# Reciprocal roots on VectorE and paced row transfers in a one-core attention and expert kernel

## The chip, the core and the metric

The kernel runs on one core of a Trainium2 chip. The metric is the device time of one execution in microseconds. The engines are TensorE (PE), VectorE (DVE), ScalarE (ACT), GpSimd (POOL) and SyncE (SP). Each works through its own instructions in a fixed order, and they meet through semaphores. SP issues the plain DMAs. POOL issues the DMAs whose rows are chosen by an index computed on the chip.

## What is computed

Sixteen samples of 128 channels and 1024 tokens go through a linear attention block and a mixture of eight experts with the two best experts per token. Three places need a reciprocal square root per token: the norm ahead of the attention (r1), the norm of its output (rms), and the norm ahead of the experts (r2).

```python
x = x + attention(_ln_c(x))        # rmsnorm, qkv, softmax of q over channels and of k over tokens,
                                   # context = k v^T, out = context q, W_out, rmsnorm
t = _to_tokens(x)
h = _ln_t(t)                       # norm per token
probs = softmax(h @ gate_w + gate_b)
top2_vals, top2_idx = top_k(probs, 2)
for w1, bb1, w2, bb2, we in experts:
    acc += we[:, None] * (gelu(h @ w1 + bb1) @ w2 + bb2)
x = _from_tokens(t + acc, x)
```

## The kernel before

**Stages.** The attention of a sample (`attention(n, g)`, one function on each of PE, ACT, DVE) turns the input to tokens, makes q, k, v per tile of 128 tokens, the context, and the attention's output, adds the input, and norms each token. The gate picks two experts per token, and `find_rows` computes where each token's row goes. POOL's `send(n, i)` scatters the rows into `rows_in` in DRAM, sorted by expert: 16 sends per sample, one for each tile and choice. Two samples make a group. For a group there are 23 blocks of 256 rows, each of one expert. A block is loaded by SP (`load_block`), transposed, run through two products (`turn_block`, `up`, `down` on PE, with `take_xt` and `gelu` on ACT between them), taken out of PSUM with the bias by DVE (`take_y`, L932) and stored to `rows_out`. PE has one PSUM bank for block outputs, `y_ps`. POOL's `fetch(n, i)` gathers the rows back, 16 per sample. ACT weighs them (`weigh`, L581), DVE adds them (`add_rows`, L941 and L942), PE turns them (`join`), ACT takes them out, SP stores them.

**Order.** The order on each engine is written out by hand in units. Every step has a slot, `PE_SLOT`, `ACT_SLOT`, `DVE_SLOT` or `POOL_SLOT`, counted from the sample's start; samples start 42 units apart (the first three 25, the fourth 33.5). Each engine walks through the units (`ticks()`) and issues what has its slot there, behind waits on semaphores. A unit is no fixed time: an engine runs as early as its order and its waits allow. Blocks of a group are spread over 84 units. Sends have 1.25 units each from slot 91, fetches 1.25 units each in the gaps between sends, 280 units after the start of their sample. ACT weighs a tile 4 units after its second fetch.

**Roots.** POOL computes them in `power(n, g)` as a power with exponent -0.5 on 128x8 values: r1 at slot 8.25 (L463), rms at slot 51 in two steps (L467 adds a small number, L469 takes the root), r2 at slot 64.25 (L473). They lie in the same queue as sends and fetches. r1 waits for DVE's `stats1` (L804 to L812), rms for ACT's squares (L562), r2 for `stats2` (L814 to L823). ACT scales q, k, v by r1 as it takes them out of PSUM (L539), DVE's norms use rms (L753), its logits (L781) and normed rows (L794) use r2.

Of the kernel before, what the change touches and what calls it, by code (L numbers as in the profile page):

```python
# [5 lines left out]
ALU = mybir.AluOpType  # L6
# [59 lines left out]
UP, DOWN = 5.25, 10.5  # L66
XT, GELU, TAKE_Y = 1, 1.5, 1.5
BLOCK_AFTER, FETCH_AFTER, FETCH_PHASE = 3, 13, 28
SCALE, ADD, JOIN = 4, 6, 8.25


def at(n, slot):

    return START[n] + round(4 * PACE[n] * slot) / 4

# [55 lines left out]

def uses_before(q, r):

    return (q - r + RING - 1) // RING


def build(nc, x, w_qkv, w_out, b_out, g_norm, g_out, gate_w, gate_b, w1, b1, w2, b2, out):
# [7 lines left out]
    with ExitStack() as ctx:  # L145
# [18 lines left out]
        minus_half = sb("minus_half", [P, TILES])  # L164
        rms_eps = sb("rms_eps", [P, TILES])
# [33 lines left out]
        st1 = sb("st1", [P, 5, TILES])  # L199
        r1 = sb("r1", [P, TILES])  # L200
# [17 lines left out]
        ss = sb("ss", [P, 2, TILES])  # L218
        r_rms = sb("r_rms", [P, TILES])
# [3 lines left out]
        r2 = sb("r2", [P, TILES])  # L223
        xf_tok = sb("xf_tok", [P, XF_RING, TILES, CH])
# [41 lines left out]
        s_st1, s_r1 = sem("stats1_step"), sem("r1_done")  # L266
# [13 lines left out]
        s_rms, s_y, s_x1 = sem("rms_step"), sem("normed_out"), sem("x1_done")  # L280
        s_st2, s_r2, s_xf = sem("stats2_step"), sem("r2_done"), sem("xf_done")
# [844 lines left out]
```

## Time and profile before

| what | value |
|---|---|
| median of three runs | 936.89 us (933.63 to 937.54) |
| the profiled execution | 935.34 us, its span 933.6 us |
| PE busy, mean granted clock | 73%, 0.868 of 2.4 GHz |
| POOL, DVE, ACT busy | 65%, 57%, 56% |

Busy shares are averages over the whole span. A stage with no blocks yet (to 134 us), a stage with sends but hardly any fetches (to some 264 us), a steady stage with both, and a last stage with blocks and fetches alone follow one another. Issue time of a POOL transfer (0.30 us ahead of each) is not counted as busy.

### The profile page before, as it was taken

The page shows a single profiled execution, that of the slowest core. Times are in us where ns is not written, and L with a number is a line of the kernel's source. Part 1 is how long each engine was busy: PE and PEld are TensorE (multiplying, and loading weights), DVE is VectorE, ACT ScalarE, POOL GpSimd, SP SyncE. Part 2 cuts the span into 40 slices and gives each one's busy share as a digit, 9 for nine tenths or more (in the row PEclk, how much of TensorE's full clock was granted, in tenths as well). Part 3 has the DMA queues.
Part 4 walks back from the last instruction along what each step waited for, and adds up shares of the span by engine and source line. Part 5 has one row for each costly group of instructions (what it writes and reads, how often), then busy time and mean ns, then how long its engine had stood idle before and what let it go on. Part 6 is the DMA issues. An engine that isn't in the chain of part 4 may idle for free.

```text
span 933.6 us, 15264 instructions
## 1 busy us (share of the span) xinstructions
PE 680.6 (73%) x3979; PEld 573.7 (61%) x3979; DVE 536.5 (57%) x1839; ACT 519.1 (56%) x1382; POOL 603.6 (65%) x602
## 2 busy tenths in 40 slices
PE   4464628888978797888887796979788867778700
PEld 2342527677767685777675776758576756667600
DVE  3586964757568564766666756757486555122211
ACT  1433315756656674758576675657474836356632
POOL 1107677071676777687877787677767777777274
PEclk9877758999979899898989797989998998899955
DMA  7301236566657767566767676766756687879522
GB/s 173 107 23 31 90 99 198 160 212 209 204 177 223 220 190 246 167 210 199 225 201 236 186 229 195 213 204 184 257 169 190 204 256 222 247 221 311 200 76 67
DMA packets 120862, 173.44 MB, mean 186 GB/s; under 512 B 20792, under 2 KB 82888, under 8 KB 120776
## 3 DMA queue, kind: packets, MB, share of 16 engines
q1 hardware_dynamic: 103352, 138.65, 48.1%
q0 software_dynamic: 16384, 33.59, 12.1%
q8 instruction: 34, 0.56, 0.3%
q14 instruction: 52, 0.43, 0.2%
q10 hardware_dynamic: 1040, 0.21, 0.1%
HBM read 112.86 MB, written 62.14 MB: 187 GB/s over the span
## 4 chain that ended last, share of the span: by engine, by line
POOL 28%; PE 24%; DVE 13%; issue 12%; DMA 9%; ACT 8%; SPq 4%; POOLq 0%; DVEq 0%; ACTq 0%
POOL rows_in L484 14%; POOL y_rows L498 7%; PE ab L993 6%; PE y_ps L1058 5%; PE h_ps L1048 5%; DMA y_rows<-rows_out,row_back 5%; PE ab L981 3%; DMA rows_out<-yb 3%; POOL r L473 2%; POOL r_rms L469 2%; PE ab L968 2%; POOL r L463 2%; DVE bn L687 2%; ACT L544 2%; ACT qkv L548 2%
## 5 line engine op out<-in xcount | busy, mean ns | idle before, releaser
L484 POOL DMA_INDIRECT rows_in<-xf_tok,row_of x256 | 263.8, 1030 | 144.6 <-issue 72.7
L498 POOL DMA_INDIRECT y_rows<-rows_out,row_back x256 | 251.7, 983 | 93.9 <-issue 77.5
L1058 PE MATMUL y_ps<-wb,hid 128*128 128x128 f32 x1472 | 214.8, 293 | 77.7 <-DVE yb L932 61.7
L1058 PEld LDWEIGHTS y_ps<-wb,hid 128*128 128x128 f32 x1472 | 202.7, 206 | 104.7 <-issue 50.5
L1048 PE MATMUL h_ps<-xt,wb 128*128 128x256 f32 x736 | 210.8, 413 | 0.0
L594 ACT ACTIVATE hid<-h_ps,wb 128x256 f32<-128x256 f32 x368 | 159.3, 480 | 61.4 <-PE h_ps L1048 61.2
L932 DVE TENSOR_TENSOR yb<-y_ps,wb 128x256 f32<-128x256 f32 x184 | 77.1, 419 | 154.1 <-PE y_ps L1058 153.8
L1048 PEld LDWEIGHTS h_ps<-xt,wb 128*128 128x128 f32 x736 | 142.6, 212 | 21.3
L588 ACT ACTIVATE xt<-t_ps 128x256 f32<-128x256 f32 x184 | 71.7, 390 | 116.7 <-PE t_ps L1039 116.6
L581 ACT ACTIVATE y_rows<-y_rows,share 128x128 f32<-128x128 f32 x256 | 89.4, 408 | 69.7 <-DMA y_rows<-rows_out,row_back 69.7
L539 ACT ACTIVATE qkv<-ab,r 128x392 f32<-128x392 f32 x128 | 74.7, 589 | 84.1 <-PE ab L981 61.8
L981 PE MATMUL ab<-wqkv_t,x_sb 128*128 128x392 f32 x256 | 106.3, 531 | 16.4 <-DVE gate_f L756 14.3
L1039 PE MATMUL t_ps<-ident,xb 128*128 128x128 f32 x368 | 77.1, 294 | 27.0 <-DMA xb<-rows_in 24.3
L993 PE MATMUL ab<-qkv 128*128 128x129 f32 x256 | 55.1, 401 | 32.1 <-ACT qkv L548 32.1
L993 PEld LDWEIGHTS ab<-qkv 128*128 128x128 f32 x256 | 51.0, 305 | 35.4 <-ACT qkv L548 35.3
L1039 PEld LDWEIGHTS t_ps<-ident,xb 128*128 128x128 f32 x368 | 49.2, 151 | 38.0 <-DMA xb<-rows_in 30.8
L981 PEld LDWEIGHTS ab<-wqkv_t,x_sb 128*128 128x128 f32 x256 | 48.2, 207 | 37.7 <-DVE gate_f L756 17.3
L463 POOL TENSOR_TENSOR r<-st,minus_half 128x8 f32<-128x8 f32 x16 | 26.8, 1673 | 67.6 <-DVE st L812 67.4
L968 PE MATMUL ab<-ident,x_tok 128*128 128x128 f32 x128 | 23.1, 310 | 47.7 <-DVE x_tok L942 47.6
L941 DVE TENSOR_TENSOR x_tok<-x_tok,y_rows 128x512 f32<-128x512 f32 x32 | 22.1, 691 | 49.8 <-ACT y_rows L581 49.7
L968 PEld LDWEIGHTS ab<-ident,x_tok 128*128 128x128 f32 x128 | 16.3, 157 | 54.5 <-DVE x_tok L942 54.0
L753 DVE SCALAR_TENSOR_TENSOR x_tok<-ab,r_rms,g_out_bc 128x128 f32<-128x128 f32 x128 | 37.2, 343 | 13.9 <-POOL r_rms L469 13.8
(165 smaller groups left out, 926.3 us busy)
## 6 DMA issues: line engine op xcount, KB each, us to landing
wb<-experts SPq DMA_DIRECT2D x184, 321.0 KB, 4.1
xb<-rows_in SPq DMA_DIRECT2D x184, 128.0 KB
rows_out<-yb SPq DMA_DIRECT2D x184, 128.0 KB
rows_in<-zeros SPq DMA_DIRECT2D x78, 128.0 KB, 2.2
x_sb<-in_x_dram SPq DMA_DIRECT2D x16, 512.0 KB, 3.9
out_dram<-out_sb SPq DMA_DIRECT2D x32, 256.0 KB, 2.5
rows_in<-xf_tok,row_of POOLq DMA_INDIRECT x256
y_rows<-rows_out,row_back POOLq DMA_INDIRECT x256, 3.1
```

What stands on the lines that cost most here:

```text
L484: pool.indirect_dma_start(out=rows_in[group_of(n) % 2], out_offset=bass.IndirectOffsetOnAxis(ap=row_of[:, n % X1_RING, k, t:t + 1], axis=0 ...
L498: pool.indirect_dma_start(out=y_rows[:, r, k, :], out_offset=None, in_=rows_out[p % OUT_BUFS][0:BLOCKS[p] * ROWS, :], in_offset=bass.Indir ...
L539: act.activation(qkv[:, t, 0:QKV], ab[:, BANK_OF[f"Q{t}"], 0:QKV], ACT.Copy, scale=r1[:, t:t + 1]).then_inc(s_qkv, 1)
L581: act.activation(y_rows[:, r, i, :], y_rows[:, r, i, :], ACT.Copy, scale=share[:, n % X1_RING, i, t:t + 1]).then_inc(s_scaled, 1)
L588: act.activation(xt[:, q % 2, :], t_ps[:, 0:ROWS], ACT.Copy).then_inc(s_xt, 1)
L594: act.activation(hid[:, q % 2, k, :], h_ps[:, q % 2, k * ROWS:(k + 1) * ROWS], ACT.Gelu, bias=wb[:, q % RING, B1_COL + k:B1_COL + k + 1]). ...
L932: dve.tensor_tensor(yb[:, q % RING, :, :], y_ps[:, 0:ROWS].rearrange("p (s c) -> p s c", c=CH), wb[:, q % RING, B2_COL:B2_COL + CH].unsque ...
L981: pe.matmul(claim(n, f"Q{t}")[:, 0:QKV], x_sb[:, n % 2, t * P:(t + 1) * P], wqkv_t[:, :], start=True, stop=True).then_inc(s_qkv_mm, 1)
L993: last = pe.matmul(bank[:, 0:P + 1], qkv[:, t, K_COL:V_COL], qkv[:, t, V_COL:QKV + 1], start=t == 0, stop=t == TILES - 1)
L1039: last = pe.transpose(t_ps[:, i * P:(i + 1) * P], xb[:, r, i, :], ident[:, :])
L1048: last = pe.matmul(h_ps[:, q % 2, k * ROWS:(k + 1) * ROWS], wb[:, r, k * P:(k + 1) * P], xt[:, q % 2, :], start=True, stop=True)
L1058: last = pe.matmul(y_ps[:, i * P:(i + 1) * P], hid[:, q % 2, k, i * P:(i + 1) * P], wb[:, r, HIDDEN + k * CH:HIDDEN + (k + 1) * CH], start ...
```

## The change

- `power` on POOL is removed, with its two constant tiles and their memsets. A root becomes ten dependent operations on DVE: `guess` (five: a shift and a subtraction on the bit pattern, then a first correction) and `improve` (five: a second correction).
- `root_guess(n)` and `root_end(n)` take the root of the next sample's r1 and this sample's rms together, on 128x16 values, at slots 50.5 and 51.25; one more operation adds the small number. The first r1 has its own run (`root_first`). r2 gets its ten operations at 61.25 and 61.5.
- ACT's scaling of q, k, v and its squares now wait for `s_root`, which counts the steps of these operations.
- `in_step(g)` is called ahead of every send and fetch: POOL waits until all blocks are taken out (`s_yb`) whose `take_y` slot lies at least four units before the slot of the transfer.
- About forty slots move by 0.25 to 3.25 units; sends start at 92 instead of 91, a group's blocks and fetches about one unit later, `take_y` 0.25 units later.

```diff
-ACT_SLOT = {"x_tok0": 1, "x_tok1": 3.75, "qkv": 15.75, "exp_q": 34, "exp_k": 34.25, "q_ch0": 40.75, "ctx_t": 41.75,
-            "q_ch1": 42.25, "square0": 46.75, "square1": 48.5, "square2": 49, "exp": 76.5}
-DVE_SLOT = {"bn1_0": 4.75, "bn1_1": 5.75, "stats1": 5.75, "inverse": 11.5, "gx": 24.25, "k_part": 24, "q_max": 26.75,
-            "q_shift": 28, "k_max": 29, "k_shift": 31.5, "q_sum": 36, "q_norm": 36.75, "ctx": 39.75, "mix": 45.5,
-            "norm0": 54, "norm1": 55, "norm2": 56, "x1": 58, "bn2_0": 59.5, "bn2_1": 60.75, "stats2": 62.25,
-            "logits": 67, "scores": 72.25, "xf0": 77.75, "xf1": 79.25, "pick": 83, "place": 87.5, "table": 89}
-POOL_SLOT = {"r1": 8.25, "rms": 51, "r2": 64.25, "send": 91}
+ACT_SLOT = {"x_tok0": 1.5, "x_tok1": 3.25, "qkv": 15.75, "exp_q": 34, "exp_k": 34.75, "q_ch0": 41, "ctx_t": 42,
+            "q_ch1": 42.5, "square0": 47, "square1": 48.25, "square2": 49, "exp": 76.5}
+DVE_SLOT = {"bn1_0": 3, "bn1_1": 5, "stats1": 7, "inverse": 11.5, "gx": 26.5, "k_part": 27.25, "q_max": 28.75,
+            "q_shift": 30, "k_max": 29.5, "k_shift": 31.5, "q_sum": 36, "q_norm": 39.75, "ctx": 40, "mix": 44.5, "root_first": 7.5, "root_a": 50.5, "root_b": 51.25,
+            "norm0": 54.5, "norm1": 55, "norm2": 56, "x1": 58, "bn2_0": 59.5, "bn2_1": 59.75, "stats2": 61, "root2_a": 61.25, "root2_b": 61.5,
+            "logits": 67.5, "scores": 72.75, "xf0": 78, "xf1": 78.75, "pick": 82.5, "place": 87.25, "table": 88.75}
+POOL_SLOT = {"send": 92}
+AHEAD = 4
...
+def root_slot(n, part):
+
+    if n < 0:
+        return at(0, DVE_SLOT["root_first"])
+    own = at(n, DVE_SLOT[f"root_{part}"])
+    return own if n == BATCH - 1 else max(own, at(n + 1, DVE_SLOT["stats1"]) + 0.25)
...
-            def power(n, g):
-                if g == at(n, POOL_SLOT["r1"]):
-                    wait(pool, s_qkv, n * TILES)
-                    pool.wait_ge(s_st1, n * ST1 + ST1)
-                    pool.tensor_tensor(r1[:, :], st1[:, 4, :], minus_half[:, :], ALU.pow).then_inc(s_r1, 1)
-                if g == at(n, POOL_SLOT["rms"]):
-                    wait(pool, s_y, n * 3)
-                    pool.wait_ge(s_ss, (n + 1) * TILES)
-                    pool.tensor_tensor(ss[:, 1, :], ss[:, 0, :], rms_eps[:, :], ALU.add).then_inc(s_rms, 1)
-                    pool.wait_ge(s_rms, n * 2 + 1)
-                    pool.tensor_tensor(r_rms[:, :], ss[:, 1, :], minus_half[:, :], ALU.pow).then_inc(s_rms, 1)
-                if g == at(n, POOL_SLOT["r2"]):
-                    wait(pool, s_xf, n * 2)
-                    pool.wait_ge(s_st2, n * ST2 + ST2)
-                    pool.tensor_tensor(r2[:, :], st2[:, 3, :], minus_half[:, :], ALU.pow).then_inc(s_r2, 1)
...
+            def in_step(g):
+
+                wait(pool, s_yb, sum(BLOCK_SLOT[q] + DOWN + TAKE_Y + AHEAD <= g for q in range(ALL_BLOCKS)))
...
-                    power(n, g)
                     for i in range(2 * TILES):
                         if g == at(n, POOL_SLOT["send"]) + SEND_STEP * i:
+                            in_step(g)
                             send(n, i)
                         if g == FETCH_SLOT[n][i]:
+                            in_step(g)
                             fetch(n, i)
...
-                        act.wait_ge(s_r1, n + 1)
+                        act.wait_ge(s_root, roots(n))
...
+            def guess(v, y, t, step, base):
+
+                then(dve.tensor_scalar(t.bitcast(I32), v.bitcast(I32), 1, None, ALU.logical_shift_right), step, base + 1)
+                then(dve.tensor_scalar(y.bitcast(I32), t.bitcast(I32), -1.0, HALF_EXP, ALU.mult, ALU.add), step, base + 2)
+                then(dve.tensor_tensor(t, y, y, ALU.mult), step, base + 3)
+                then(dve.scalar_tensor_tensor(out=t, in0=t, scalar=-NEWTON[1], in1=v, op0=ALU.mult, op1=ALU.mult),
+                     step, base + 4)
+                dve.scalar_tensor_tensor(out=y, in0=t, scalar=NEWTON[0], in1=y, op0=ALU.add, op1=ALU.mult).then_inc(step, 1)
+
+            def improve(v, y, t, u, out, step, base):
+
+                then(dve.tensor_tensor(t, y, y, ALU.mult), step, base + 6)
+                then(dve.tensor_tensor(t, t, v, ALU.mult), step, base + 7)
+                then(dve.tensor_scalar(u, t, 0.375, -1.25, ALU.mult, ALU.add), step, base + 8)
+                then(dve.tensor_tensor(u, u, t, ALU.mult), step, base + 9)
+                dve.scalar_tensor_tensor(out=out, in0=u, scalar=1.875, in1=y, op0=ALU.add, op1=ALU.mult).then_inc(step, 1)
...
+            def root_guess(n):
+                k = root_rows(n)
+                if n < BATCH - 1:
+                    dve.wait_ge(s_st1, (n + 2) * ST1)
+                dve.wait_ge(s_ss, (n + 1) * TILES)
+                then(dve.tensor_scalar(spread[:, 1, :], ss[:, :], RMS_EPS, None, ALU.add), s_root, roots(n) + 1)
+                guess(spread[:, k, :], root_y[:, k, :], root_t[:, 0, k, :], s_root, roots(n) + 1)
+
+            def root_end(n):
+                k = root_rows(n)
+                dve.wait_ge(s_qkv, (n + 1) * TILES)
+                wait(dve, s_inverse, n + 1)
+                wait(dve, s_y, n * 3)
+                dve.wait_ge(s_root, roots(n) + 6)
+                improve(spread[:, k, :], root_y[:, k, :], root_t[:, 0, k, :], root_t[:, 1, k, :], root[:, k, :], s_root,
+                        roots(n) + 1)
```

## Rows read from the trace of the kernel before

**Rows 1.** Page, parts 1 and 4: busy time by engine; shares of the chain.
```profile
PE 680.6 (73%) x3979; PEld 573.7 (61%) x3979; DVE 536.5 (57%) x1839; ACT 519.1 (56%) x1382; POOL 603.6 (65%) x602
...
POOL 28%; PE 24%; DVE 13%; issue 12%; DMA 9%; ACT 8%; SPq 4%; POOLq 0%; DVEq 0%; ACTq 0%
```
**Rows 2.** Groups by line, POOL: busy us, mean ns, idle before and its releasers.
```profile
L484 POOL DMA_INDIRECT rows_in<-xf_tok,row_of x256 | 263.8, 1030 | 144.6 <-issue 72.7 <-DVE row_of L877 69.5 <-DMA rows_out<-yb 2.1
L498 POOL DMA_INDIRECT y_rows<-rows_out,row_back x256 | 251.7, 983 | 93.9 <-issue 77.5 <-DMA rows_out<-yb 16.1 <-PE t_ps L1039 0.3
L469 POOL TENSOR_TENSOR r_rms<-ss,minus_half 128x8 f32<-128x8 f32 x16 | 28.7, 1793 | 1.3
L473 POOL TENSOR_TENSOR r<-st,minus_half 128x8 f32<-128x8 f32 x16 | 27.2, 1700 | 7.0 <-DVE st L823 6.6
L463 POOL TENSOR_TENSOR r<-st,minus_half 128x8 f32<-128x8 f32 x16 | 26.8, 1673 | 67.6 <-DVE st L812 67.4
```
**Rows 3.** Windows: length, then busy us of PE, PEld, DVE, ACT, POOL; clock.
```profile
153.65:199.31 45.66, 35.72 (x209) 30.61 (x210) 30.44 (x111) 26.35 (x60) 17.17 (x16) 0.89 0.54 162
199.31:240.68 41.37, 37.32 (x248) 31.40 (x248) 28.53 (x100) 27.84 (x76) 15.09 (x14) 1.00 0.72 218
240.68:695.16 454.48, 373.23 (x2234) 320.66 (x2233) 298.13 (x1020) 290.13 (x781) 340.72 (x325) 0.89 0.68 207
...
695.16:812.24 117.08, 87.55 (x529) 75.05 (x529) 56.83 (x192) 63.23 (x164) 90.92 (x90) 0.91 0.72 220
812.24:881.20 68.96, 57.60 (x361) 50.83 (x362) 17.07 (x35) 41.57 (x117) 42.70 (x44) 0.94 0.81 261
```
**Rows 4.** Timeline of POOL, steady stage: start us, length us, instruction, [idle before].
```profile
460.63 1.74 POOL L473 TENSOR_TENSOR r<-st,minus_half 128x8 f32<-128x8 f32 x1
...
493.72 1.68 POOL L463 TENSOR_TENSOR r<-st,minus_half 128x8 f32<-128x8 f32 x1 [4.30 <-DVE st L812]
...
500.53 1.95 POOL L484 DMA_INDIRECT rows_in<-xf_tok,row_of  x1 [0.30 <-issue]
502.79 0.96 POOL L484 DMA_INDIRECT rows_in<-xf_tok,row_of  x1 [0.30 <-issue]
```
**Rows 5.** Chain of work, windows 200 to 245 and 405 to 515 us.
```profile
199.31 1.39 POOL r L463
...
204.25 0.05 DVE x_tok L753
...
467.97 3.94 DMA y_rows<-rows_out,row_back
...
476.35 3.67 PE ab L993 x16
```
**Rows 6.** Timeline of DVE around the second statistics of a sample.
```profile
500.43 1.22 DVE L764 TENSOR_TENSOR x_tok<-x_tok 128x1024 f32<-128x1024 f32 x1
...
503.69 0.17 DVE L816 TENSOR_TENSOR st<-bn 128x8 f32<-128x8 f32 x1
503.90 0.17 DVE L817 TENSOR_TENSOR st<-bn 128x8 f32<-128x8 f32 x1
...
504.66 0.17 DVE L823 TENSOR_TENSOR st<-st 128x8 f32<-128x8 f32 x1
```
**Rows 7.** Timeline of POOL, last stage.
```profile
884.15 0.95 POOL L498 DMA_INDIRECT y_rows<-rows_out,row_back  x1 [16.10 <-DMA rows_out<-yb]
...
923.21 0.95 POOL L498 DMA_INDIRECT y_rows<-rows_out,row_back  x1 [0.30 <-issue]
```
**Rows 8.** Waits, 240.68 to 696.84 us: total us, times, longest.
```profile
DVE yb L932 <- PE y_ps L1058: 60.4, 42, 3.1
...
DVE q_stat L727 <- ACT qkv L544: 33.1, 9, 4.5
...
POOL r L463 <- DVE st L812: 26.4, 9, 4.4
...
DVE gate_f L781 <- POOL r L473: 16.5, 9, 3.3
```

More of the change, by code:

```diff
@@ L63 @@
+POOL_SLOT = {"send": 92}
 SEND_STEP = FETCH_STEP = 1.25
+AHEAD = 4
 LOAD_X = -12
 UP, DOWN = 5.25, 10.5
-XT, GELU, TAKE_Y = 1, 1.5, 1.5
-BLOCK_AFTER, FETCH_AFTER, FETCH_PHASE = 3, 13, 28
-SCALE, ADD, JOIN = 4, 6, 8.25
+XT, GELU, TAKE_Y = 1, 1.5, 1.75
+BLOCK_AFTER, FETCH_AFTER, FETCH_PHASE = 4, 13, 29
+SCALE, ADD, JOIN = 4, 6, 7.5
+HALF_EXP = 1595932665.0
+NEWTON = (0.703952253 * 2.38924456, 0.703952253)
 def at(n, slot):
     return START[n] + round(4 * PACE[n] * slot) / 4
+def root_slot(n, part):
[3 more added lines that the diff above has]
+    return own if n == BATCH - 1 else max(own, at(n + 1, DVE_SLOT["stats1"]) + 0.25)
@@ L129, in wait, with roots @@
         eng.wait_ge(sem, value)
+def roots(n):
+    return 0 if n < 0 else 10 + 11 * n
 def uses_before(q, r):
@@ L198, in build @@
         bn1 = sb("bn1", [P, TILES, 6])
-        st1 = sb("st1", [P, 5, TILES])
-        r1 = sb("r1", [P, TILES])
+        st1 = sb("st1", [P, 4, TILES])
+        spread = sb("spread", [P, 2, TILES])
+        root = sb("root", [P, 2, TILES])
+        root_y = sb("root_y", [P, 2, TILES])
+        root_t = sb("root_t", [P, 2, 2, TILES])
         inverse = sb("inverse", [P, TILES])
@@ L223, in build @@
         r2 = sb("r2", [P, TILES])
+        root2_y = sb("root2_y", [P, TILES])
+        root2_t = sb("root2_t", [P, 2, TILES])
         xf_tok = sb("xf_tok", [P, XF_RING, TILES, CH])
@@ L539, in attention @@
                     act.activation(qkv[:, t, 0:QKV], ab[:, BANK_OF[f"Q{t}"], 0:QKV], ACT.Copy,
-                                   scale=r1[:, t:t + 1]).then_inc(s_qkv, 1)
+                                   scale=root[:, 0, t:t + 1]).then_inc(s_qkv, 1)
                 if g == at(n, ACT_SLOT["exp_q"]):
@@ L558, in attention @@
                     if h == 0:
-                        wait(act, s_rms, n * 2)
+                        act.wait_ge(s_root, roots(n))
                     act.wait_ge(s_fin, n * 3 + h + 1)
@@ L684, in attention @@
                     if h == 0:
-                        wait(dve, s_r1, n)
+                        wait(dve, s_root, roots(n - 1))
                     for t in range(h * HT, (h + 1) * HT):
@@ L691, in attention @@
                     dve.wait_ge(s_st1, n * ST1 + 1)
+                    wait(dve, s_inverse, n)
                     stats1(n * ST1)
+                if n == 0 and g == root_slot(-1, "a"):
+                    root_first()
+                if g == root_slot(n, "a"):
+                    root_guess(n)
+                if g == root_slot(n, "b"):
+                    root_end(n)
                 if g == at(n, DVE_SLOT["inverse"]):
-                    dve.wait_ge(s_r1, n + 1)
-                    dve.tensor_tensor(inverse[:, :], st1[:, 4, :], r1[:, :], ALU.mult).then_inc(s_inverse, 1)
+                    dve.wait_ge(s_root, roots(n))
+                    dve.tensor_tensor(inverse[:, :], spread[:, 0, :], root[:, 0, :], ALU.mult).then_inc(s_inverse, 1)
                 if g == at(n, DVE_SLOT["gx"]):
@@ L747, in attention @@
                     if h == 0:
-                        dve.wait_ge(s_rms, n * 2 + 2)
+                        dve.wait_ge(s_root, roots(n + 1))
                         wait(dve, s_join, (n - X1_RING + 1) * 2)
@@ L754, in attention @@
                             out=x1_tok[:, n % X1_RING, t, :], in0=bank[:, k * WIDE:k * WIDE + P],
-                            scalar=r_rms[:, t:t + 1], in1=g_out_bc[:, :], op0=ALU.mult, op1=ALU.mult)
+                            scalar=root[:, 1, t:t + 1], in1=g_out_bc[:, :], op0=ALU.mult, op1=ALU.mult)
                     dve.tensor_tensor(
@@ L758, in attention @@
                         bank[:, 0:count * WIDE].rearrange("p (t c) -> p t c", c=WIDE)[:, :, P:WIDE],
-                        r_rms[:, tiles[0]:tiles[0] + count].unsqueeze(2).broadcast_to((P, count, EXPERTS)),
+                        root[:, 1, tiles[0]:tiles[0] + count].unsqueeze(2).broadcast_to((P, count, EXPERTS)),
                         ALU.mult).then_inc(s_y, 1)
@@ L767, in attention @@
                         dve.wait_ge(s_x1, n + 1)
-                        wait(dve, s_r2, n)
+                        wait(dve, s_r2, n * ROOT)
                     for t in range(h * HT, (h + 1) * HT):
@@ L775, in attention @@
                     stats2(n * ST2)
+                if g == at(n, DVE_SLOT["root2_a"]):
+                    wait(dve, s_xf, n * 2)
+                    dve.wait_ge(s_st2, (n + 1) * ST2)
+                    guess(st2[:, 3, :], root2_y[:, :], root2_t[:, 0, :], s_r2, n * ROOT)
+                if g == at(n, DVE_SLOT["root2_b"]):
+                    dve.wait_ge(s_r2, n * ROOT + 5)
+                    improve(st2[:, 3, :], root2_y[:, :], root2_t[:, 0, :], root2_t[:, 1, :], r2[:, :], s_r2, n * ROOT)
                 if g == at(n, DVE_SLOT["logits"]):
@@ L789, in attention @@
                     if h == 0:
-                        dve.wait_ge(s_r2, n + 1)
+                        dve.wait_ge(s_r2, (n + 1) * ROOT)
                         if n >= XF_RING:
@@ new lines, in root_rows, with root_first @@
+            def root_rows(n):
+                return slice(1, 2) if n == BATCH - 1 else slice(0, 2)
+            def root_first():
+                dve.wait_ge(s_st1, ST1)
+                k = slice(0, 1)
+                guess(spread[:, k, :], root_y[:, k, :], root_t[:, 0, k, :], s_root, 0)
+                dve.wait_ge(s_root, 5)
+                improve(spread[:, k, :], root_y[:, k, :], root_t[:, 0, k, :], root_t[:, 1, k, :], root[:, k, :], s_root, 0)
+            def root_guess(n):
[5 more added lines that the diff above has]
+                guess(spread[:, k, :], root_y[:, k, :], root_t[:, 0, k, :], s_root, roots(n) + 1)
```

29 lines of the change are left out of this document (12 added, 17 removed).

## The prediction

> **What bounds the kernel now.** I read the page's busy shares and its chain of work first. No engine is above 73%, and POOL holds the largest share of the chain that ended last, 28% [rows 1]. POOL is an engine of DMA issues here, so the next view is its groups by line: 256 sends (L484) and 256 fetches (L498), about 1.0 us each with 0.30 us of issue idle before each one, and three groups of 16 power operations of 1.7 to 1.8 us [rows 2]. Per sample that is (263.8 + 251.7 + 72.7 + 77.5)/16 = 41.6 us of transfers and (28.7 + 27.2 + 26.8)/16 = 5.2 us of roots, 46.8 us in all.
>
> The windows cut at the first root of a sample say against what that stands [rows 3]. With sends alone in POOL's queue, one sample took 45.7 and the next 41.4 us. Once fetches are in it as well, nine samples took 454.5 us, 50.5 each, and POOL's 46.8 us are 93% of that. PE had 373.2/9 = 41.5 us of work, at a granted clock of 0.89, and DVE 298.1/9 = 33.1 us.
>
> POOL's timeline shows the missing 7% and the harm [rows 4]. r2 of a sample (460.63) stands between sends of the sample before. r1 (493.72) makes POOL wait 4.3 us for DVE's statistics, with 14 ready sends queued behind it; nine such waits make 26.4 us in the stretch, 2.9 per sample [rows 8]. The chain then goes on from a fetch: its DMA from 467.97, ACT's weighing, the exponentials, the context products at 476.35 [rows 5], and so to the next statistics for which POOL waits. So in the steady stage the wait that ends last is a place in POOL's order: sends, a root, a fetch.
>
> At the end POOL decides again, but in another way: it idles 16.1 us until the last block is stored (884.15), then issues 32 fetches up to 923.21 [rows 7]. No root is in there.
>
> **The change part by part.**
> *Roots leave POOL.* 5.2 us per sample go, and so does the wait for the statistics (2.9 us). POOL's floor becomes 41.6 us per sample.
>
> *Roots on DVE.* A root has 10 operations. r1 of sample n+1 and the output norm's root of sample n share one run of 11 on 16 columns, and r2 has 10 on 8. That is 21 per sample, each waiting for the one before. The nearest rows are the seven operations of the second statistics, dependent and 8 columns wide: from 503.69 to the start of the seventh at 504.66, six steps, with two of them back to back [rows 6]. A dependent step is 0.21 us (503.69 to 503.90). 21 x 0.207 = 4.35 us per sample; bounds 21 x 0.17 = 3.6 and 21 x 0.25 = 5.3, since the columns double in half of them. DVE's load becomes 33.1 + 4.35 = 37.5 us per sample.
>
> On the path it takes the place of POOL's roots. In the sample without fetches the chain runs from r1 at 199.31 through POOL until DVE's first norm at 204.25, 4.9 us [rows 5]; the 11 operations take 11 x 0.207 = 2.3. So this loop would go from 41.4 to 38.7 us. r2 costs 2.1 us in DVE's line, where DVE now waits for it (16.5 us in nine samples, 1.8 each [rows 8]): nothing on balance.
>
> *r1 joined to the root of the sample before.* r1 now waits for the squares of the sample before. POOL already had the two next to each other in its line, and ACT's evictions that use r1 stand 6.5 units behind it. I cost it at nothing. If that cover is gone, DVE waits for ACT's squares at slot 50.5 rather than at 54, 3.5 units, about 3.7 us, with block outputs queued behind it and PE waiting for those.
>
> *The first four samples.* Roots are on the path there, and DVE is given 4 x 4.35 = 17 us more against 4 x 5.2 = 21 us that POOL loses. The bounds are +17 and -21 if only one of the two counts; they nearly cancel, so I take 0 and keep 6 us either way.
>
> *Each transfer waits for block outputs.* On POOL only sends and fetches are queued behind this wait. Three steps wait for those: the first block load of a group on SP, ACT's weighing, and the normed rows of two samples later on DVE. A sample has 32 transfers at 1.25 units, 40 of 42 units, so time lost is hardly won back. The nearest row is the wait that goes, 2.9 us per sample [rows 8]: 0 to 2.9. I take the middle, inside the coupling below.
> At the end the fetches of sample 13 are held back to the last group's blocks. The last 16 may start about six blocks from the end, which at 68.96/23 = 3.0 us per block [rows 3] is 18 us, and the store follows. 16 fetches take 20 us. Then come the 32. I add 2 us; bounds -5 (loads less disturbed by early fetches) and +20 (one batch exposed).
>
> *About forty moved slots.* Most move by a unit or two beside neighbours on the same engine. The largest moves are the key maximum on DVE (24 to 27.25), behind the evictions it waited for, and the query norm (36.75 to 39.75), further from the exponential. Their waits are small against the two above: 0, with 2 us per sample either way. Two memsets at the start are 0.1 us each and hidden.
>
> **What is late next.** Three engines now lie close: POOL 41.6, PE 37.3 us of work in a 41.4 us sample at full granted clock [rows 3], and DVE 37.5. PE ran that sample 90% busy, and POOL is at 93% now. With POOL at the same 93%, 41.6/0.93 = 44.7; the loop and PE lie below it. I take 44.5 us per sample, so 2.9 us of waits stay.
>
> *The sum*, against the profiled execution: span 933.6 us, 935.34 with what lies around it, which is 1.55 below the median.
> - Eleven samples, from the fifth r1 to the last: 45.66 + 41.37 + 454.48 = 541.5 us before, 11 x 44.5 = 489.5 after: -52.
> - From the last r1 to the first block of the last group, 117.1 us before: one more sample at 44.5 for 49.2, and two roots (3.4 us) out of the queue of the last sends: -8.
> - The last group's 23 blocks and the 32 fetches: +2, taken as +3 with the store.
> Span 876.6, profiled execution 878.3, median 880.
>
> **A rule against the change.** One transfer of 0.96 us took 1.95 at 500.53 [rows 4], just as DVE began an addition of two operands in SBUF of 1.22 us (500.43 [rows 6]). So DVE's operations can hold up POOL's transfers. During the short dependent operations that follow (503.69 to 504.66) the transfer at 502.79 took 0.96 [rows 4], unstretched; I charge nothing for them.
> The Trainium skill, page "SBUF — State Buffer", section "Who interferes with whom", says that a DVE instruction with two SBUF inputs contends with a GpSimd instruction that reads SBUF, and the loser is blocked for the whole instruction. The stretched transfer agrees with it; whether short operations matter is what the sum and this rule see differently.
>
> **The rivals.**
> (A) Short operations stall POOL. 14 of the 21 read two SBUF operands; 14 x 0.17 = 2.4 us per sample, POOL's floor 44.0, at 0.93 some 47 per sample, 11 x 2.5 = 27 us more than forecast: 907. For it: the 1.95 us transfer. Against it: the unstretched one beside short operations. That is the mechanism by which the page's rule would cost time.
> (B) DVE becomes the bound. DVE idles (454.5 - 298.1)/9 = 17.4 us per sample. Take off the waits for r2 (1.8) and for the exponential (33.1/9 = 3.7), which the chain leads back to a fetch [rows 5, 8]; 11.9 stay, and with 37.5 the sample is 49.4: 9 x 1.1 = 10 us and 5 at the end off, 922.
> (C) Slower. DVE waits 60.4/9 = 6.7 us per sample for PE's block outputs [rows 8], and PE, with one output buffer, for DVE. If roots in DVE's order push evictions back as much as they take POOL's waits away, all idle but the 1.8 stays: 37.5 + 15.6 = 53.1 per sample, 9 x 2.6 = +23: 960. It decides from 13 us of remaining idle per sample on.
> (D) POOL runs at its floor: 42 us per sample, 11 x 2.5 = 27 less: 852.
> (E) The change does not free POOL: the new waits hold it as long as roots did (5 us per sample). About 936.
>
> **How the numbers follow.** Forecast 0.53, A 0.11, B 0.13, C 0.11, D 0.07, E 0.05. Faster by over 0.5% (about what a measurement of this kernel can tell from no change): 0.84; within: 0.05; slower: 0.11. The range leaves out C, E and some of D: 850 to 924.
>
> **What would show it.** POOL's groups without roots; POOL's sends no longer broken by waits for the statistics; 43 to 46 us between the same DVE step of neighbouring samples; PE's granted clock at or above 0.9; the last 32 fetches still some 40 us. It would be wrong if DVE's idle before block outputs grows, if POOL's idle before transfers, now 0.30 us, becomes microseconds behind block outputs, or if transfers grow past 1.1 us on average.

## The result and the profile after

The changed kernel takes 858.48 us (median of 10 runs, 855.19 to 863.70) against 936.64 us for the kernel before (median of 10), a ratio of 0.9167 with a 95% interval of 0.9143 to 0.9191. It is faster by 78 us; 880 had been predicted, with a range of 850 to 924. The profiled execution below took 852.47 us, 6 us less than its own median, and its span is 850.7 us.

The page of the changed kernel, parts 1 and 4, against [rows 1]:

```profile
PE 635.7 (75%) x3979; PEld 529.6 (62%) x3979; DVE 590.3 (69%) x2185; ACT 518.6 (61%) x1382; POOL 515.5 (61%) x536
...
PE 27%; DVE 26%; issue 11%; POOL 11%; DMA 9%; ACT 8%; SPq 5%; POOLq 0%; DVEq 0%; ACTq 0%
```

POOL lost 88 us of work and fell from 28% to 11% of the chain; DVE gained 54 us and rose from 13% to 26%. POOL's groups of the changed kernel, against [rows 2], hold transfers and some set-up at the start; no root is left. The transfers take as long as before (258.4 + 254.7 = 513.1 us, before 515.5):

```profile
L486 POOL DMA_INDIRECT rows_in<-xf_tok,row_of x256 | 258.4, 1009 | 220.2 <-DVE row_of L943 86.1 <-DVE yb L998 67.4 <-issue 65.8
L504 POOL DMA_INDIRECT y_rows<-rows_out,row_back x256 | 254.7, 995 | 104.8 <-issue 65.3 <-DVE yb L998 38.7 <-PE t_ps L1105 0.6
```

To compare stages in all kernels I cut at one DVE step of a sample, the first operation of the key maximum (`k_fold`, L719 after the change). The windows hold nine samples of the steady stage, the seventh to the sixteenth; columns as in [rows 3]. The kernel before:

```profile
256.94:710.97 454.03, 372.90 (x2234) 320.44 (x2234) 299.17 (x1022) 289.31 (x779) 340.67 (x323) 0.89 0.68 208
```

The changed kernel, same view:

```profile
242.98:630.89 387.91, 336.50 (x2229) 283.69 (x2228) 327.02 (x1211) 288.00 (x778) 294.20 (x290) 0.99 0.80 244
```

A sample falls from 50.4 to 43.1 us. The same cut gives the whole ledger of the two profiled executions, with the experiment that moves the roots alone (e3, below) beside it:

| stretch, us | before | after | difference | predicted | roots alone, difference |
|---|---|---|---|---|---|
| to the fifth sample's step | 168.6 | 160.8 | -7.8 | 0 | -4.7 |
| eleven samples | 542.3 | 470.1 | -72.2 | -52 | -52.3 |
| the last sample's step to the last send | 94.4 | 83.0 | -11.4 | -8 | -11.2 |
| last send to last fetch | 117.8 | 126.4 | +8.6 | +3 | -1.3 |
| after it | 10.4 | 10.4 | 0 | 0 | 0 |

One number tells most of what follows, the **fill** of POOL's queue: (its busy time + 0.30 us of issue for each of 288 transfers in nine samples) over the length of the window. Before it is (340.7 + 86.4)/454.0 = 94%, after (294.2 + 86.4)/387.9 = 98%. Two waits of the kernel before in its window (total, times, longest):

```profile
DVE yb L932 <- PE y_ps L1058: 56.7, 40, 3.1
...
POOL r L463 <- DVE st L812: 25.0, 8, 4.4
```

The waits of the changed kernel in its window show what is left of idle time on POOL:

```profile
POOL rows_in L486 <- issue: 36.9, 121, 0.3
POOL y_rows L504 <- issue: 35.7, 117, 0.3
DVE yb L998 <- PE y_ps L1124: 33.8, 27, 3.5
...
PE y_ps L1124 <- DVE yb L998: 32.5, 20, 2.7
...
POOL rows_in L486 <- DVE yb L998: 11.4, 23, 1.8
POOL y_rows L504 <- DVE yb L998: 8.7, 25, 0.9
```

Waits for the statistics are gone. 48 transfers now end their wait on a block output (the pacing), 20.1 us, but 0.30 us of each is issue: 20.1 - 48 x 0.30 = 5.7 us are real, 0.6 per sample, the longest 1.8. DVE's idle before block outputs fell from 56.7 us (60.4 in the slightly longer window of [rows 8]) to 33.8.

### The profile page after: what moved, and what is told of

Its sections match the earlier page's. It is cut to its first block, busy times and chain, and to the rows that moved or that the text cites. A ratio compares the mean times of both kernels' runs of the same rounds, so it can differ in the third digit from the quotient of the medians.

```text
span 850.7 us, 15602 instructions
## 1 busy us (share of the span) xinstructions
PE 635.7 (75%) x3979; PEld 529.6 (62%) x3979; DVE 590.3 (69%) x2185; ACT 518.6 (61%) x1382; POOL 515.5 (61%) x536
## 4 chain that ended last, share of the span: by engine, by line
PE 27%; DVE 26%; issue 11%; POOL 11%; DMA 9%; ACT 8%; SPq 5%; POOLq 0%; DVEq 0%; ACTq 0%
POOL y_rows L504 9%; PE y_ps L1124 7%; PE ab L1047 7%; PE h_ps L1114 5%; DMA y_rows<-rows_out,row_back 5%; DMA xb<-rows_in 3%; PE ab L1059 3%; DVE yb L998 2%; SPq L371 2%; POOL rows_in L486 2%; PE t_ps L1105 2%; PE ab L1034 2%; ACT y_rows L588 2%; SPq L360 2%; DVE bn L694 1%
## 5 line engine op out<-in xcount | busy, mean ns | idle before, releaser
L486 POOL DMA_INDIRECT rows_in<-xf_tok,row_of x256 | 258.4, 1009 | 220.2 <-DVE row_of L943 86.1
L504 POOL DMA_INDIRECT y_rows<-rows_out,row_back x256 | 254.7, 995 | 104.8 <-issue 65.3
L1124 PE MATMUL y_ps<-wb,hid 128*128 128x128 f32 x1472 | 203.5, 282 | 60.6 <-DVE yb L998 47.0
L1124 PEld LDWEIGHTS y_ps<-wb,hid 128*128 128x128 f32 x1472 | 190.3, 196 | 91.3 <-ACT hid L601 53.2
L1114 PE MATMUL h_ps<-xt,wb 128*128 128x256 f32 x736 | 195.3, 389 | 0.0
L1114 PEld LDWEIGHTS h_ps<-xt,wb 128*128 128x128 f32 x736 | 132.1, 196 | 20.4
L1047 PE MATMUL ab<-wqkv_t,x_sb 128*128 128x392 f32 x256 | 107.4, 531 | 21.5 <-DVE gate_f L770 16.7
L546 ACT ACTIVATE qkv<-ab,root 128x392 f32<-128x392 f32 x128 | 74.7, 589 | 78.9 <-PE ab L1047 53.5
L1105 PEld LDWEIGHTS t_ps<-ident,xb 128*128 128x128 f32 x368 | 46.4, 145 | 30.0 <-DMA xb<-rows_in 25.7
L1059 PE MATMUL ab<-qkv 128*128 128x129 f32 x256 | 39.7, 318 | 12.8 <-ACT qkv L555 12.8
L1059 PEld LDWEIGHTS ab<-qkv 128*128 128x128 f32 x256 | 36.7, 227 | 17.3 <-ACT qkv L555 17.0
L767 DVE SCALAR_TENSOR_TENSOR x_tok<-ab,root,g_out_bc 128x128 f32<-128x128 f32 x128 | 37.1, 341 | 0.0
L569 ACT ACTIVATE square<-ab 128x128 f32<-128x128 f32 x128 | 34.6, 321 | 1.2 <-PE ab L1081 1.2
```

The source lines that it names most:

```text
L486: pool.indirect_dma_start(out=rows_in[group_of(n) % 2], out_offset=bass.IndirectOffsetOnAxis(ap=row_of[:, n % X1_RING, k, t:t + 1], axis=0 ...
L504: pool.indirect_dma_start(out=y_rows[:, r, k, :], out_offset=None, in_=rows_out[p % OUT_BUFS][0:BLOCKS[p] * ROWS, :], in_offset=bass.Indir ...
L546: act.activation(qkv[:, t, 0:QKV], ab[:, BANK_OF[f"Q{t}"], 0:QKV], ACT.Copy, scale=root[:, 0, t:t + 1]).then_inc(s_qkv, 1)
L1047: pe.matmul(claim(n, f"Q{t}")[:, 0:QKV], x_sb[:, n % 2, t * P:(t + 1) * P], wqkv_t[:, :], start=True, stop=True).then_inc(s_qkv_mm, 1)
L1059: last = pe.matmul(bank[:, 0:P + 1], qkv[:, t, K_COL:V_COL], qkv[:, t, V_COL:QKV + 1], start=t == 0, stop=t == TILES - 1)
L1105: last = pe.transpose(t_ps[:, i * P:(i + 1) * P], xb[:, r, i, :], ident[:, :])
```

## The experiments

Line numbers differ from kernel to kernel. Ratios are to the kernel before, with 95% intervals. Windows hold the same nine samples, cut as above.

**The parts apart: e3, e4, e2, e1.** Taken one after the other, in medians: the roots alone (e3) bring some 70 us, the moved slots on top of them (e1) 16 more, and the pacing, which is all that then separates e1 from the changed kernel, takes 8 back.

e3 has the roots on DVE at the old slots (`root_first` 6.5, second roots at 62.5 and 62.75, right behind the old statistics), without pacing. The diff is against the changed kernel.

```diff
+            "root_first": 6.5, "root_a": 50.5, "root_b": 51.25,
...
-POOL_SLOT = {"send": 92}
+POOL_SLOT = {"send": 91}
...
-                            in_step(g)
                             send(n, i)
...
-                            in_step(g)
                             fetch(n, i)
```

> The kernel before with the roots on VectorE, no pacing and all other slots as before. Theory 1: most of the gain is here, 43 to 46 us per sample in the steady stage, 860 to 890 us. Theory 3 (the moved slots make the gain, with the key maximum behind the evictions and the query norm later): over 910 us. Theory 2: over 910 us as well.

Measured 865.89 us, 0.9232 (0.9179 to 0.9285): some 70 of the 78 us. Its windows:

```profile
252.70:654.00 401.30, 346.32 (x2234) 291.20 (x2234) 330.74 (x1211) 286.63 (x779) 289.46 (x292) 0.97 0.77 237
```

That is 44.6 us per sample, POOL's fill (289.5 + 86.4)/401.3 = 94%, as before. POOL still idles, in another place; its timeline in e3, around the first sends of two samples:

```profile
402.76 0.94 POOL L505 DMA_INDIRECT y_rows<-rows_out,row_back  x1 [0.30 <-issue]
410.69 1.00 POOL L487 DMA_INDIRECT rows_in<-xf_tok,row_of  x1 [6.99 <-issue]
...
588.17 1.00 POOL L487 DMA_INDIRECT rows_in<-xf_tok,row_of  x1 [7.00 <-issue]
```

DVE's timeline in e3, just before the first of the two:

```profile
409.40 0.28 DVE L941 TENSOR_REDUCE row_f<-placed 128x16 f32<-128x128 f32 x1
409.72 0.17 DVE L942 CAST row_of<-row_f 128x16 int32<-128x16 f32 x1
```

The send needs row indices that DVE finishes at 409.89; the code's wait (`s_place`) names them, though the view says "issue". There are seven such waits of 1.0 to 7.0 us in the window, 24.8 us in all. They are as long as r1's waits were before (25.0 us by the same cut).

e4 has all moved slots and nothing else: roots on POOL, no pacing.

```diff
-POOL_SLOT = {"r1": 8.25, "rms": 51, "r2": 64.25, "send": 91}
+POOL_SLOT = {"r1": 8.25, "rms": 51, "r2": 64.25, "send": 92}
...
-BLOCK_AFTER, FETCH_AFTER, FETCH_PHASE = 3, 13, 28
+BLOCK_AFTER, FETCH_AFTER, FETCH_PHASE = 4, 13, 29
```

> The kernel before with the moved slots alone; roots on POOL at their old slots, no pacing. Theory 1: POOL still holds 46.8 us of work per sample, so the steady stage stays at 49.5 to 51.5 us per sample, 925 to 945 us. Theory 3: under 905 us.

Measured 908.87 us, 0.972 (0.9671 to 0.9768). The windows of e4:

```profile
251.70:681.50 429.80, 353.43 (x2239) 298.77 (x2239) 296.10 (x1023) 289.82 (x778) 333.96 (x325) 0.96 0.72 221
```

The waits of e4 in that window (total, times, longest), where POOL waits for the statistics:

```profile
POOL r L463 <- DVE st L812: 9.2, 5, 1.9
```

The time lies between what the two theories had said. The wait for the statistics falls from 25.0 to 9.2 us, the sample to 47.8, the fill rises to (334.0 + 86.4)/429.8 = 98%. So moved slots are worth 27 us of the eleven samples with roots on POOL (542.3 to 515.7, in an execution 5 us below its median), and 15 us with roots on DVE (490.1 in e3, 474.7 in e1, both without pacing). I had costed them at nothing.

e2 is the kernel before with the pacing alone.

```diff
+            def in_step(g):
+                wait(pool, s_yb, sum(BLOCK_SLOT[q] + DOWN + TAKE_Y + AHEAD <= g for q in range(ALL_BLOCKS)))
...
+                            in_step(g)
```

> The kernel before with the wait for block outputs added to sends and fetches; roots stay on POOL, no slot moves. Theory 1: POOL is full already and late against its slots, so the wait is mostly over when POOL comes to it; 930 to 950 us, nothing gained. Theory 2: faster than before by more than 20 us, under 915.

Measured 945.96 us, 1.0109 (1.0082 to 1.0136), 1% slower. The steady sample is as before (50.6 us); from the last send to the last fetch it takes 124.1 us for 117.8.

e1 is the changed kernel without the pacing.

```diff
-                            in_step(g)
                             send(n, i)
...
-                            in_step(g)
                             fetch(n, i)
```

> The changed kernel without the wait of sends and fetches for block outputs; everything else stays. Theory 1 (the roots held POOL's queue: 5.2 us of roots and 2.9 us of waits for statistics per sample): the steady stage stays at 42 to 45 us per sample, and the last fetches start some 5 us earlier, so 850 to 868 us. Theory 2 (the pacing makes the gain, since transfers that run ahead collide with block loads): block loads wait longer, PE's waits for them grow, over 900 us.

Measured 850.25 us, 0.9075 (0.9029 to 0.9120), 8 us less than the changed kernel, whose interval it does not meet. Its windows:

```profile
249.00:638.80 389.80, 340.45 (x2229) 287.80 (x2228) 327.90 (x1211) 288.07 (x779) 300.04 (x292) 0.98 0.79 244
```

43.3 us per sample, fill (300.0 + 86.4)/389.8 = 99%. So pacing gains nothing in the steady stage. Against e3, from which it differs by the moved slots alone, the waits at first sends go from 24.8 to 1.6 us. The nine samples shrink by only 11.5, as the transfers take 1.03 us each in place of 0.99, 10 us more in all; what stretches a transfer is told under rival A below. The two profiled executions are equally long (852.2 us here), as that of the changed kernel lies 6 us below its median; the price stands in the timed runs.

**Where the pacing costs: e5, e8.** e5 paces up to the last send only; e8 is e5 with eight units in place of four, the last two lines below.

```diff
-                wait(pool, s_yb, sum(BLOCK_SLOT[q] + DOWN + TAKE_Y + AHEAD <= g for q in range(ALL_BLOCKS)))
+                wait(pool, s_yb, 0 if g > LAST_SEND else
+                     sum(BLOCK_SLOT[q] + DOWN + TAKE_Y + AHEAD <= g for q in range(ALL_BLOCKS)))
...
-AHEAD = 4
+AHEAD = 8
```

> The changed kernel with the pacing only up to the last send; the fetches behind it run free. If the pacing costs its 8.6 us only in the last stage (from the last send to the last fetch 126.4 us against 117.8), that stage falls to 117 to 120 us, the steady stage stays at 42.5 to 43.2 us per sample, and the time is 846 to 854 us. If the pacing costs in the steady stage as well, the time stays above the kernel without any pacing (850).

> As the kernel with pacing only up to the last send, but transfers may be eight units ahead of the block outputs instead of four. If the pacing holds GpSimd up by its own waits (2.2 us per sample in the steady stage of the changed kernel), those waits shrink and the steady stage falls below 42.5 us per sample, 840 to 848 us. If the waits only show that GpSimd has time to spare, nothing changes: 846 to 854 us.

Measured 851.52 us, 0.9085 (0.9056 to 0.9113), and 850.94 us, 0.909 (0.9051 to 0.9129): both as e1. Their steady samples, still paced, take 43.4 and 43.6 us. So the price of 7 to 8 us lies behind the last send. POOL's timeline of the changed kernel there:

```profile
766.54 0.94 POOL L504 DMA_INDIRECT y_rows<-rows_out,row_back  x1 [0.30 <-issue]
781.15 0.94 POOL L504 DMA_INDIRECT y_rows<-rows_out,row_back  x1 [13.67 <-DVE yb L998]
...
801.24 0.94 POOL L504 DMA_INDIRECT y_rows<-rows_out,row_back  x1 [0.30 <-issue]
...
840.27 0.95 POOL L504 DMA_INDIRECT y_rows<-rows_out,row_back  x1 [0.31 <-issue]
```

DVE's timeline of the changed kernel, the block outputs that release the first and precede the last of these:

```profile
780.45 0.42 DVE L998 TENSOR_TENSOR yb<-y_ps,wb 128x256 f32<-128x256 f32 x1 [1.55 <-PE y_ps L1124]
...
794.50 0.42 DVE L998 TENSOR_TENSOR yb<-y_ps,wb 128x256 f32<-128x256 f32 x1
```

The last held batch starts behind the block output of 780.45, six blocks from the end. Its 16 fetches take 20.1 us, the six blocks only 14.1. So the last 32 fetches start 6.7 us after the last block output (794.50 to 801.24); before the change they did so 3.4 us after it (880.78 to 884.15 [rows 7]), and in e5 3.1. DVE's timeline of the kernel before, the last block output:

```profile
880.78 0.42 DVE L932 TENSOR_TENSOR yb<-y_ps,wb 128x256 f32<-128x256 f32 x1
```

DVE's timeline of e5, the same:

```profile
797.22 0.42 DVE L1002 TENSOR_TENSOR yb<-y_ps,wb 128x256 f32<-128x256 f32 x1
```

POOL's timeline of e5, the first of the last 32 fetches:

```profile
800.35 0.94 POOL L508 DMA_INDIRECT y_rows<-rows_out,row_back  x1 [16.93 <-DMA rows_out<-yb]
```

That is +3.4 of the ledger's +8.6. The other +5.2 lie ahead of it: from the last send to the last block output 80.6 us pass, in e5 76.5, before 75.4. The two last block outputs of the changed kernel come 2.3 and 3.4 us after their predecessors, in e5 1.8 and 2.0; that held fetches beside them slow their loads was not tried.

**What bounds the sample: e6, e7.** e6 is e1 with four operations per sample on POOL (5.2 us), at the old roots' slots and of their kinds, that wait for nothing and that nobody reads.

```diff
+            def idle_power(n, g):
+                some, out = ones[:, 0:TILES], idle_pow[:, n, :, :]
+                if g == at(n, POOL_SLOT["r1"]):
+                    pool.tensor_tensor(out[:, 0, :], some, minus_half[:, :], ALU.pow)
...
+                    idle_power(n, g)
```

> The changed kernel without pacing, with four idle operations per sample put back on GpSimd at the old places of the roots (three powers and an addition on constants); nothing waits for them and they wait for nothing. If the room that the roots took in GpSimd's queue was what they cost (5.2 us per sample), the steady stage rises from 43.3 to 47 to 48.5 us per sample and the time to 890 to 910 us. If it was their place in a line of waits (statistics, root, norm), it stays under 44.5 us per sample and 865 us.

Measured 893.89 us, 0.9537 (0.9499 to 0.9574), 44 us more than e1. The windows of e6:

```profile
245.40:672.80 427.40, 349.48 (x2230) 296.62 (x2229) 327.89 (x1212) 289.68 (x778) 340.82 (x328) 0.95 0.73 222
```

One of its groups of idle operations:

```profile
L488 POOL TENSOR_TENSOR idle_pow<-ones,minus_half 128x8 f32<-128x8 f32 x16 | 27.6, 1726 | 0.3
```

The sample grows by 4.2 us (43.3 to 47.5) for 5.2 us of operations, and the fill is (340.8 + 86.4)/427.4 = 100%. With real roots on POOL at the same slots, which wait and are waited for, it is 47.8 (e4). So at these slots room in POOL's queue is nearly all that a root costs in the steady stage.

e7 is e1 with the twenty root operations of a sample run a second time on DVE into a tile that nobody reads, 4.2 us more per sample at 0.21 us each.

```diff
+            def again_guess(n, i):
+                k = slice(0, 2) if i == 0 else slice(0, 1)
+                base = 20 * n + 10 * i
+                wait(dve, s_twin, base)
+                guess(spread[:, k, :], twin[:, 0, k, :], twin[:, 1, k, :], s_twin, base)
...
+                    again_guess(n, 0)
...
+                    again_improve(n, 0)
```

> The changed kernel without pacing, with each run of the twenty root operations of a sample done a second time on VectorE, on tiles that nobody reads: 4.2 us per sample more for VectorE. If GpSimd's 41.6 us of transfers are the bound now, VectorE has room: under 1.5 us per sample more, 850 to 866 us. If VectorE is as near its limit (84% busy in the steady stage), the sample grows by 3 to 4.2 us: 880 to 900 us.

Measured 893.59 us, 0.9542 (0.9503 to 0.9582), 43 us more than e1. The windows of e7:

```profile
262.00:679.60 417.60, 356.66 (x2229) 301.50 (x2228) 360.85 (x1391) 286.33 (x778) 292.13 (x293) 0.92 0.74 229
```

The longest of its waits on POOL, in the same window:

```profile
POOL rows_in L488 <- issue: 80.4, 144, 6.2
```

46.4 us per sample, 3.1 more for 4.2; 10.5 us more ahead of the fifth sample. POOL's fill falls to 91%: eight first sends idle 3.1 to 6.2 us, as in e3, because the row indices come late from DVE. So DVE is no cheap place for more work: it sets when the indices are there, well before it is full (360.9/417.6 = 86%).

**Shorter roots: e9.** e1 with a second correction of lower order, three operations in place of five.

```diff
-                then(dve.tensor_tensor(t, t, v, ALU.mult), step, base + 7)
-                then(dve.tensor_scalar(u, t, 0.375, -1.25, ALU.mult, ALU.add), step, base + 8)
-                then(dve.tensor_tensor(u, u, t, ALU.mult), step, base + 9)
-                dve.scalar_tensor_tensor(out=out, in0=u, scalar=1.875, in1=y, op0=ALU.add, op1=ALU.mult).then_inc(step, 1)
+                then(dve.scalar_tensor_tensor(out=t, in0=t, scalar=-0.5, in1=v, op0=ALU.mult, op1=ALU.mult),
+                     step, base + 7)
+                dve.scalar_tensor_tensor(out=out, in0=t, scalar=1.5, in1=y, op0=ALU.add, op1=ALU.mult).then_inc(step, 1)
```

> The changed kernel without pacing, each root two operations shorter: the second correction is a plain Newton step of three operations instead of five, so a sample has 17 operations instead of 21, 0.83 us less of VectorE. If VectorE shares the bound with GpSimd at the price that doubling showed (3.1 us per sample for 4.2), the sample falls by 0.5 to 0.8 us and the time to 838 to 846 us. If GpSimd's transfers alone hold the sample now (42.2 of 43.3 us), nothing changes: 847 to 854 us.

Measured 842.42 us, 0.8996 (0.8960 to 0.9032), less than both kernels and 8 us less than e1, whose interval it just touches. The time lies in the first range, but not for its reason: the steady sample falls by 0.2 us only (to 43.1), where POOL's queue is full. 3.5 us fall away ahead of the fifth sample's step and 4 more in the two samples after it.

**Which slots: e10, e11, e12.** e10 is the kernel before with the moved slots of the attention on PE, ACT and DVE alone; e11 with those of sends, blocks and fetches alone; e12 with three of e11's five.

```diff
-POOL_SLOT = {"r1": 8.25, "rms": 51, "r2": 64.25, "send": 91}
+POOL_SLOT = {"r1": 8.25, "rms": 51, "r2": 64.25, "send": 92}
-XT, GELU, TAKE_Y = 1, 1.5, 1.5
-BLOCK_AFTER, FETCH_AFTER, FETCH_PHASE = 3, 13, 28
-SCALE, ADD, JOIN = 4, 6, 8.25
+XT, GELU, TAKE_Y = 1, 1.5, 1.75
+BLOCK_AFTER, FETCH_AFTER, FETCH_PHASE = 4, 13, 29
+SCALE, ADD, JOIN = 4, 6, 7.5
```

> The kernel before with the moved slots of the attention alone (on TensorE, ScalarE and VectorE); sends, blocks, fetches, block outputs and joins at their old slots, roots on GpSimd, no pacing. If the earlier order of the statistics on VectorE shortens GpSimd's wait for them, all of the gain of the moved slots is here: 900 to 915 us, 47 to 48 us per sample. If it is the later sends and blocks, which put fewer transfers ahead of a root, it stays at 930 to 940 us.

> The kernel before with the other moved slots alone: sends, blocks and fetches one unit later, block outputs 0.25 later, joins 0.75 earlier; attention slots, roots and pacing as before. In the kernel before two sends stand ahead of r1 and thirteen ahead of r2; one unit later it is one and twelve. If that makes the steady gain of the moved slots, the sample falls from 50.5 to 48 to 49 us and the time to 910 to 922 us. If the steady gain needs the attention's slots as well, it stays at 50 to 50.5 us, 928 to 940 us.

> As the run with sends, blocks, fetches, block outputs and joins moved, but block outputs and joins at their old slots, so sends, blocks and fetches are one unit later and nothing else. If the place of the roots among the sends is the cause, this has the same sample as that run within 0.4 us. If it is the earlier join or the later block output, it stays at 50 to 50.5 us.

Measured 924.27 us, 0.9866 (0.9820 to 0.9912), 927.58 us, 0.9907 (0.9870 to 0.9944), and 931.14 us, 0.9945 (0.9913 to 0.9976). No theory of e10 or e11 is met in full: e10 lies between its two, and e11 has the sample of its second and a time just below it. The steady sample stays at 50.4, 50.3 and 50.0 us; as e11 gains nothing there, e12 decides nothing. Of the eleven samples e10 takes off 2.8 us and e11 5.7, and both together (e4) 27: in the steady stage the slots work together and not in either half. In the timed runs the halves bring 12 and 9 us and both 27, so the halves do gain elsewhere, e10 most of it between the last sample's step and the last send (94.4 to 88.8 us). POOL's wait for the statistics is 17.1 us in e10, 25.2 in e11 and 9.2 in e4; in e10 it falls by 8 us and the sample stays, so it is not the whole of it. Which slots must move together stays open.

## Why the prediction held, and where it missed

**What bounds the kernel** was read rightly: e6 puts the operations back, and 44 of the 86 us between e1 and the kernel before come back, 4.2 of 7.1 per steady sample; the rest came with the slots and the waits. The terms of the roots held too. e3, the roots without the moved slots, gave 44.6 us per sample where 44.5 was forecast, and -52.3 us in eleven samples where -52 was. That it fits so well is luck: taking POOL's fill over from the trace, 41.6/0.93, gave the right size for a reason I did not have. The idle that left the statistics' wait came back at the first send of a sample, 24.8 us for 25.0.

**A root on DVE** costs what the rows said. DVE's timeline of the changed kernel, first and second operation of the joined run of 11 and what follows it, then three operations of some 12 to 21 us later:

```profile
483.24 0.17 DVE L858 TENSOR_SCALAR spread<-ss 128x8 f32<-128x8 f32 x1
483.45 0.21 DVE L827 TENSOR_SCALAR root_t<-spread 128x16 int32<-128x16 int32 x1
...
485.55 0.42 DVE L998 TENSOR_TENSOR yb<-y_ps,wb 128x256 f32<-128x256 f32 x1
...
495.00 0.17 DVE L830 SCALAR_TENSOR_TENSOR root_t<-root_t,st 128x8 f32<-128x8 f32 x1
...
501.14 0.68 DVE L719 TENSOR_TENSOR k_fold<-qkv 128x512 f32<-128x512 f32 x1
...
504.50 1.22 DVE L728 TENSOR_TENSOR qkv<-qkv,q_stat 128x1024 f32<-128x1024 f32 x1
```

The run takes 485.55 - 483.24 = 2.31 us, forecast 2.3, and the steady window has a single wait for ACT's squares ahead of such a run, of 0.3 us: joining r1 to it was free.

**Rival A** (short operations stall POOL) fell. POOL's timeline of the changed kernel at the same time:

```profile
494.89 0.96 POOL L486 DMA_INDIRECT rows_in<-xf_tok,row_of  x1 [0.30 <-issue]
...
501.21 1.46 POOL L504 DMA_INDIRECT y_rows<-rows_out,row_back  x1 [0.30 <-DVE yb L998]
...
504.24 0.95 POOL L504 DMA_INDIRECT y_rows<-rows_out,row_back  x1 [0.30 <-DVE yb L998]
```

A transfer beside five root operations keeps its 0.96 us, and all sends take 1009 ns on average for 1030 before, all fetches 995 for 983.

What does stretch a transfer is a longer DVE operation that is already running. 38 of the 512 transfers of the changed kernel took over 1.12 us. 37 of them began while an addition, subtraction or maximum of two operands in SBUF of over 0.5 us was running on DVE, as the one at 501.21 beside the operation begun at 501.14; each ended 0.82 to 0.85 us after that operation. Of 63 transfers that were running when such an operation began, as the one at 504.24 beside the operation begun at 504.50, none took over 1.03 us, and DVE's operations were not lengthened. By the Trainium skill, page "SBUF — State Buffer", section "SBUF: two separate sides", whichever starts first gets the shared port for the whole instruction, where DVE reads two operands in SBUF and GpSimd reads SBUF, and the other blocks. The trace agrees for the transfers that began second; that DVE is blocked when it begins second is not seen here. An estimate from these numbers for a root operation: 0.17 + 0.83 = 1.00 us at most for a transfer that takes 0.96 anyway. That is why A cost nothing.

**Rivals C and E** fell: DVE's idle before block outputs shrank, and POOL's pacing waits are 0.6 us per sample in the steady stage. Microseconds behind a block output, a sign of being wrong, came in the last stage alone (13.67 us at 781.15). **Rival D**, POOL at its floor, had the smallest chance but one and came nearest: 42.7 us over eleven samples (470.1/11), where D said 42 and I 44.5, and 852 us in all against 858.48 measured and my 880. **Rival B** was right that DVE comes next: not as a full engine, but by late row indices (e3, e7).

**The step that missed most** is "About forty moved slots ... Their waits are small against the two above: 0". They are worth 15 us in the eleven samples (e3 against e1) and 16 in the whole, 1.4 us per sample: inside the 2 either way that the step allowed, but not nothing. The other 5 of the 20 us by which those samples miss the forecast lie between e1 and the profiled execution of the changed kernel, which is 6 us below its median. I had priced the slots by the waits that stood in the trace of before. The wait that they remove stood in none: it appears on POOL only once the roots are gone (e3), and there the slots decide whether the indices are ready. (With roots on POOL, in e4, it is the old wait for the statistics that shrinks.) After the change they are, at 479.31 for a send at 480.86.

**Sizes that were off.** *The end*: +8.6 for +3. The batch and the six blocks were as predicted, and the term for them, +2, came out at +3.4, as a block took 14.05/6 = 2.3 us there and not the 3.0 that I averaged over the whole last stage. The other +5.2, ahead of the last block output, stood in no term. *The pacing in the steady stage*: priced at 0 to 2.9 us per sample, it cost nothing that shows (43.1 with it, 43.3 without). *The first four samples*: -7.8 for 0, of which the roots are -4.7; removing POOL's roots counts for more there than adding DVE's, though e7 shows that DVE's count too (+10.5 us for a second set). *The exit*: -11.4 for -8, the cuts not quite the same. Misses of -20, -8 and -3 against one of +6 make the profiled span 26 us shorter than the forecast 876.6; the median lies 21.5 us below.

**The clock** was in no term of the sum. In the steady windows it rose from 0.89 to 0.99. The context products show where; windows of the kernel before, cut at those products and at the time ahead of them:

```profile
474.19:476.35 2.16, 0.01 (x1) 0.00 (x0) 0.96 (x1) 2.15 (x4) 1.80 (x2) 1.00 0.54 178
476.35:480.02 3.67, 3.67 (x18) 3.67 (x19) 3.19 (x8) 3.64 (x9) 2.76 (x4) 0.54 0.20 50
```

The changed kernel, the products:

```profile
470.19:472.24 2.05, 2.05 (x17) 2.05 (x18) 2.03 (x7) 2.04 (x4) 1.63 (x2) 1.00 0.96 317
```

Before, PE idled 2.16 us and then ran 16 products in 3.67 us at 0.54, about the lower level of 1.2 GHz [rows 5]. After, it idled 0.43 us and ran them in 2.05 us at 1.00, 2.4 GHz. Those 1.6 us lie on the chain of work that ended last [rows 5]. Here the clock stayed up where PE no longer stood idle; how much of the 72 us this carried was not tried by itself.

## What to carry to other kernels

For a queue of transfers, add up per period the transfers, the issue time of each and every other operation in the queue, and compare with the period: here at 94% the rest was waits, which could be ordered away, and from 98% on only less work in the queue is left. That work includes stretch: in e1's window 22 of the 300 us are what transfers took above 0.96 us each; starting them clear of DVE's long operations was not tried. Taking a wait off such a queue shows the next one, so price moved steps by what is late once the wait is gone, not by the waits in the trace of before. A throttle that is meant to hold transfers back for other work should be tried with an end where the stage that it protects ends: here it cost 7 to 8 us in the last stage and gained nothing elsewhere.

## What the runs showed that I had not expected

- Four POOL operations per sample without a wait or a reader cost 4.2 us per sample of their 5.2 (e6): at the moved slots their dependences played little part.
- 4.2 us of extra DVE work per sample cost 3.1 us in the steady stage, at a busy share of 86% (e7), while 0.7 us less (327.9 to 321.2 us of busy time in nine samples, e9) gained only 0.2.
- Neither half of the moved slots lowers the steady sample by more than 0.2 us, and both together lower it by 2.7 (e4, e10, e11).
- PE's granted clock in the steady windows rose from 0.89 to 0.97 by work that was moved between two other engines (e3), and to 0.96 by moved slots alone (e4).
- A transfer is stretched by a long DVE operation on two operands in SBUF that began before it (37 of the 38 transfers over 1.12 us), and not by one that begins after it (none of 63).
